# Identity matmuls ahead of every unit of scores: one TensorE filler change in an eight-stage attention and mixture kernel

## What was changed

It adds calls of keep_busy and changes nothing else. No wait, no operand of the computation and no order on another engine changes. Counted over a whole run it adds 33 identity matmuls (66 matmul instructions and 66 weight loads):

- class attention, step -1: one more after units 0, 2, 4 and 6 (4);
- class attention, ahead of scores(6) in steps 0 to 3: two each (8);
- class attention, tail: one more ahead of sums_turned(1, 3) and one more ahead of normed_turned(3) (2);
- strided attention, steps 0 to 3: one ahead of each of scores(0) to scores(3). The last step had two of these four already, so 14 are new; they go into the banks O instead of S;
- strided attention, tail: one more at each of the same two places (2);
- after the experts: 11 instead of 8 (3).

```diff
-            if b < 0 and (u % 2 or not self.by_class):
+            if b < 0:
                 k.keep_busy(pe, self.T[0], 1 if self.by_class else 2)
...
             if b == B - 1 and i == 1:
-                k.keep_busy(pe, self.S[0], 1)
+                k.keep_busy(pe, self.S[0], 2)
...
             if b == B - 1:
-                k.keep_busy(pe, self.S[0], 1)
+                k.keep_busy(pe, self.S[0], 2)
...
-            if self.by_class and now:
+            if now:
                 k.keep_busy(pe, self.O[0], 1)
             scores(0, b)
...
+            if now and not self.by_class:
+                k.keep_busy(pe, self.O[0], 1)
             scores(1, b)
...
                 scores(5, b)
                 if b < 0:
                     self.project_keys(pe, 0, 3)
+                if now:
+                    k.keep_busy(pe, self.O[1], 2)
                 scores(6, b)
...
-                if last:
-                    k.keep_busy(pe, self.S[0], 1)
+                if now:
+                    k.keep_busy(pe, self.O[1], 1)
                 scores(2, b)
...
-                if last:
-                    k.keep_busy(pe, self.S[0], 1)
+                if now:
+                    k.keep_busy(pe, self.O[1], 1)
                 scores(3, b)
...
-            k.keep_busy(pe, l2f.ACC[0], 8)
+            k.keep_busy(pe, l2f.ACC[0], 11)
```

## The program it belongs to

```python
# L1_ffn: 16 heads of width 8, queries and keys from x; two attentions, each over its class of keys
logits = einsum('bqhd,bkhd->bhqk', q * scale, k)
x_pos, x_neg = masked_attn(pos), masked_attn(~pos)     # masked_attn: softmax over the class, times v
out = concatenate([(x_pos[:, :5] + x_neg[:, :5]) / 2, where(pos, x_pos, x_neg)[:, 5:]]) @ W_proj + b_proj
# L2_ffn: eight experts of 64 x 64, top two gated, then decode and layernorm
# L3_xattn: 16 heads of width 8, 512 context keys, head h sees only keys with (s - h) % 4 == 0
scores = where((s_idx - h_idx) % 4 != 0, -inf, einsum('bhtd,bhsd->bhts', q, k) * SCALE)
context = softmax(scores) @ v;  return context @ Wo + bo
```

## Where the time went without the edit

| what | value |
|---|---|
| median of 3 runs | 1122.71 us (1119.2 to 1122.84) |
| profiled execution, its own time | 1126.61 us |
| its span, first to last instruction | 1124.7 us |
| TensorE busy | 953.6 us, 85% |
| VectorE busy | 687.9 us, 61% |
| ScalarE busy | 477.2 us, 42% |
| mean granted TensorE clock | 0.885 |

### One profiled run, no edit

One profiled execution on the slowest core, in us unless ns is written; L12 is line 12 of the kernel. 1 busy time (PEld: TensorE's weight loads), 2 busy tenths in 40 slices (PEclk: granted clock), 3 DMA queues, 4 the chain that ended last, 5 costly groups with the idle time before them and its releaser, 6 DMA issues. The chain is left out here.

```text
span 1124.7 us, 17437 instructions
## 1 busy us (share of the span) xinstructions
PE 953.6 (85%) x6265; PEld 595.3 (53%) x6268; DVE 687.9 (61%) x2640; ACT 477.2 (42%) x1123; POOL 2.5 (0%) x15
## 2 busy tenths in 40 slices
PE   4999999899999999998898897256961199899998
PEld 3666666655666656666555555022420073576646
DVE  3656555666656566565455516999999935545353
ACT  3655555555546465454224435311332225212450
POOL 0000000000000000000000000000000000000000
PEclk9999999999999999999679878587855599866899
DMA  8720000000000000000000000000000000000000
GB/s 240 133 56 2 1 1 1 1 1 1 1 1 1 1 1 1 1 1 1 1 1 1 2 1 2 0 1 1 1 1 0 0 2 1 0 1 1 1 1 20
DMA packets 25478, 13.64 MB, mean 12 GB/s; under 512 B 13097, under 2 KB 23729, under 8 KB 25394
## 3 DMA queue, kind: packets, MB, share of 16 engines
q1 hardware_dynamic: 25394, 12.52, 4.5%
HBM read 11.99 MB, written 0.52 MB: 11 GB/s over the span
## 5 line engine op out<-in xcount | busy, mean ns | idle before, releaser
L443 ACT ACTIVATE wide_probs<-PS,wide_nmax 128x512 f32<-128x512 f32 (+2 forms) x256 | 140.4, 557 | 47.7 <-DVE wide_nmax L368 47.7
L368 DVE TENSOR_REDUCE wide_nmax<-PS 128x2 f32<-128x1024 f32 (+2 forms) x128 | 113.6, 888 | 33.1 <-PE PS L313 23.7
L313 PE MATMUL PS<-wide_kT,wide_qT 64*128 64x512 f32 (+2 forms) x512 | 110.2, 507 | 2.1 <-ACT wide_kT L437 2.1
L326 PE MATMUL PS<-constants,wide_probs 128*128 128x128 f32 x704 | 101.3, 278 | 0.0
L291 PE MATMUL PS<-wide_pT,wide_v 128*64 128x256 f32 (+1 forms) x768 | 90.2, 370 | 0.2 <-DVE wide_v L363 0.2
L326 PEld LDWEIGHTS PS<-constants,wide_probs 128*128 128x128 f32 x704 | 78.0, 141 | 18.6 <-ACT wide_probs L443 12.0
L93 PE MATMUL PS<-constants 128*128 128x256 f32 x260 | 75.9, 427 | 7.3 <-DVEq L98 7.3
L449 ACT COPY wide_pT<-PS 128x512 f32<-128x512 f32 (+2 forms) x128 | 57.7, 451 | 45.3 <-PE PS L326 45.3
L1530 PE MATMUL PS<-w_up_or_diagonal,constants 128*128 128x512 f32 (+2 forms) x44 | 30.6, 788 | 46.0 <-DVE w_up_or_diagonal L1670 46.0
L374 DVE COPY wide_pT<-PS 128x512 f32<-128x512 f32 (+2 forms) x128 | 66.2, 517 | 2.7
L291 PEld LDWEIGHTS PS<-wide_pT,wide_v 128*64 128x64 f32 x768 | 49.7, 136 | 29.3 <-issue 10.6
(11 more groups left out here) (426 smaller groups left out, 1760.0 us busy)
## 6 DMA issues: line engine op xcount, KB each, us to landing
ctx_by_lane<-ctx_dram SPq DMA_DIRECT2D x4, 256.0 KB, 7.7
top_w<-L_ffn_W_dram SPq DMA_DIRECT2D x2, 512.0 KB
constants<-constants_dram SPq DMA_DIRECT2D x1, 679.0 KB, 5.4
x<-x_dram SPq DMA_DIRECT2D x1, 512.0 KB, 4.2
l0x_wq<-L_xattn_Wq_dram SPq DMA_DIRECT2D x1, 512.0 KB, 9.2
l0x_wk<-L_xattn_Wk_dram SPq DMA_DIRECT2D x1, 512.0 KB, 5.4
l0x_wv<-L_xattn_Wv_dram SPq DMA_DIRECT2D x1, 512.0 KB, 6.6
l0x_bv<-L_xattn_bv_dram SPq DMA_DIRECT2D x1, 512.0 KB, 5.4
```

Of the source, the lines that this page charges most:

```text
L313: mm = pe.matmul(PS[:, self.S[qt][h], 0:self.keys(qt)], w.qT[rows, n % 2, qt * P:qt * P + P], w.kT[rows, n % 2, 0:self.keys(qt)], start=Tr ...
L326: mm = pe.transpose(PS[:, self.T[h], kt * P:kt * P + P], w.probs[:, qt, h, kt * P:kt * P + P], ident)
L368: v.tensor_reduce(w.nmax[:, (2 * n + qt) % 4, :], PS[:, self.S[qt][0]:self.S[qt][1] + 1, 0:self.keys(qt)], AX.X, ALU.max, negate=True).the ...
L443: act.activation(w.probs[:, qt, h, 0:self.keys(qt)], PS[:, self.S[qt][h], 0:self.keys(qt)], ACT.Exp, bias=w.nmax[:, (2 * n + qt) % 4, h:h ...
```

## Timing with the edit

The edit saved 1.2% of the run time.

| what | before | after |
|---|---|---|
| median of 4 runs | 1122.78 us (1119.2 to 1128.08) | 1109.76 us (1107.31 to 1113.12) |
| profiled execution, its own time | 1126.61 us | 1107.31 us |
| its span | 1124.7 us | 1105.5 us |
| mean granted TensorE clock | 0.885 | 0.921 |

The ratio is 0.9881, with a 95% interval of 0.9853 to 0.9909: the change makes the kernel 1.2% faster, 13 us. The forecast was 1115.4 us, its own range 1111 to 1119. The time lies inside the range of 8 in 10 and just beyond the forecast's own, where rival 3 stood.

What follows compares the result with a forecast made beforehand. TensorE was taken to set the pace in both attentions, its clock following how much of the array works. The terms sum to -7.3 us, from the median 1122.7 to 1115.4 us, range 1111 to 1119 (8 in 10: 1105 to 1125).

Steps and rivals of the forecast that it cites:

- rival 3: More is lifted than counted: strided step 0 (-3.7) and class step 0's half-clock stretch (3.9); 1108 to 1112 us, chance 0.22.
- The bound and the mechanism: In both attentions TensorE sets the pace; the clock follows how much of the array works, so full-array filler lifts it.
- The price of one identity matmul: On TensorE, one more costs 0.43 us at full clock and 0.85 at half clock where no idle time hides it.
- Step -1 (-5.3): Class attention, four new: units 1 to 4 take 12.8 instead of 19.10 us, units 0 and 6 pay 1.0; net -5.3 us.
- Ahead of scores(6) (-3.2): Class attention, eight new, hidden in idle time: steps 1 and 2 gain 1.58 us each, steps 0 and 3 nothing.
- the +1.7 of the sum: Class tail, two new: partly at half clock, 0.85 us each, so +1.7 us; 0.4 at best.
- After the experts (-2.0): Three new, hidden in 3.59 us idle; the nine behind take 3.9 instead of 6.79 us; -2.0 us, bounds 0 and -2.1.
- Strided attention (+1.1): Fourteen new: 2.6 paid in step 0, 3.0 in steps 1 to 3, 4.5 gained; +1.1 us, bounds -2.6 and +7.0.
- +0.4: Strided tail, two new: one ahead of 0.16 us idle, one ahead of 0.34; cost 0.27 + 0.09, so +0.4 us.
- Rival 1: Filler costs and the clock does not answer, in exposed strided units and step -1: +12.2 us, 1134.9 us, chance 0.13.
- Rival 2: Class step -1 falls to half clock anyway: -5.3 becomes +2.6, total +0.6, 1123.3 us; chance 0.25 together with Rival 4.
- Rival 4: The edit does nothing, idle times on both sides swallow the filler: 1122.7 us; chance 0.25 together with Rival 2.

## Afterwards

### Why the prediction was right or wrong

**The bound and the mechanism: right in the main, too simple as a rule.** Occupied is not enough: 18.34 us without any idle time ran at 1.2 GHz. Full-array work lifts, and the thin filler separates the two: the same places and the same columns, on a quarter of the rows, leave class steps 1 and 2 at their old lengths. Class step 1 took 22.3 to 22.4 us at 1.00 in all seven profiles with matmul filler on all rows ahead of scores(6), and 23.9 to 25.9 at 0.93 or less in the six without it, the thin one among them. Strided step 0 took 14.4 us in all seven profiles with such filler and 16.6 or 16.7 in the five of kernels without new filler there. But the clock does not simply follow the rows: thin filler lifted a part of strided steps 1 and 2, and 16.50 us of class step 3 ran at 1.2 GHz with five full identity matmuls in them. So the rule of the Trainium skill that the prediction weighed, page "TensorE: Matmul & The Clock Gate", section "Why this matters for your kernels", which ties a fall to TensorE standing idle, does not describe this kernel.

**The price of one identity matmul: right at full clock.** 0.43 us at full clock was predicted. In class step 1 with thin filler, where the clock is that of before (0.93), TensorE's busy time rose from 21.68 to 22.54 us for two of the same columns, 0.43 each.

**Step -1 (-5.3): the pieces right, the base wrong.** Units 1 to 4 took 2.55, 3.29, 2.46 and 4.58 us, together 12.9 against 12.8 predicted. But the 19.10 us I set against them came from one profile, and the kernel before mostly runs this step at full clock. The step that failed is "the sum is 12.8, so 6.3 us less". In its place the runs show +0.7 us (24.70 against 23.98) and a ratio of 1.0006 alone. I had a hint: the profiled execution was 3.9 us above the median. I took off those 3.9 us at the end and kept the whole 5.3 as well. A stretch that could explain such a surplus should have been asked whether it was part of it.

**Ahead of scores(6) (-3.2): right in steps 1 and 2, no fixed number in step 3.** Timeline of the kernel after around units 5 to 7 of step 1:

```profile
612.71 0.48 PE L1204 MATMUL PS<-l1f_k,l1f_q 19*128 19x256 f32 x2
...
613.79 1.13 PE L93 MATMUL PS<-constants 128*128 128x256 f32 x4
...
615.17 0.48 PE L1204 MATMUL PS<-l1f_k,l1f_q 19*128 19x256 f32 x2 [0.25 <-DVE l1f_nmax L909]
...
618.05 0.48 PE L1204 MATMUL PS<-l1f_k,l1f_q 19*128 19x256 f32 x2
```

The idle time of 1.31 us is filled but for 0.25, the unit behind takes 2.88 us as predicted, and steps 1 and 2 together lose 3.1. The step that failed is "in step 3 I leave the stretch as it is and count 0": in the first profile of the kernel after it is -6.6 us with the tail (-4.0 against 30.9 us, which step 3 and tail took without this edit in the kernels with step -1 alone and the strided part alone). Three later kernels with the edit took 28.5 us, so -2.4 against 30.9, and the second profile of the kernel after took 37.29, +3.8 against 33.5. The place was like that in step 1, the stretch behind it was longer, and I had priced only its risk, at +0.5. With the tail at full clock its two new matmuls cost 0.1 us (26.94 us, against 26.85 in the kernel with scores(6) alone), not the +1.7 of the sum.

**After the experts (-2.0): right in this profile, not shown in the median.** Timeline of the kernel after:

```profile
957.83 4.91 PE L93 MATMUL PS<-constants 128*128 128x256 f32 x22
...
965.04 4.15 PE L93 MATMUL PS<-constants 128*128 128x256 f32 x18 [2.30 <-DVEq L98]
967.94 2.14 DVE L144 TENSOR_SCALAR y<-x,ln_mv,ln_rstd 128x128 f32<-128x128 f32 x8
969.03 1.43 PE L152 MATMUL PS<-constants,y 128*128 128x128 f32 x8
```

The three are hidden in the idle time, which shrinks from 3.59 to 2.30 us. The nine take 4.15 us instead of 6.79, and the transposes end at 970.46 (969.03 + 1.43), 0.4 us behind VectorE's last rows at 970.08 (967.94 + 2.14). That is the favourable draw: by the other kernels the edit is worth 0 to -2.3, the same bounds as in the prediction. With the experts, which took 2.4 us longer in this profile, the two stages have 72.2 us after and 72.1 before.

**Strided attention (+1.1): wrong sign.** Steps 0 to 2 went from 50.2 to 45.2 us, -5.0, and alone the part gives 0.9951. The step that failed is "in step 0, which I expect to stay at half clock": with its four matmuls it ran at 1.00 and took 14.4 us in every kernel here that has full-row filler in matmul form there (five beside the kernel after, and its second profile). I had made that outcome a rival. Of steps 1 and 2 the kernel after lost every half-clock stretch, others kept one in step 1 (16.84 us at 0.90 in the strided part alone, 18.08 at 0.81 without step -1), so steps 0 to 2 are worth -2.6 to -5.0 us. The strided tail gained nothing, as predicted: step 3 with it took 16.85 us with the tail's two and 16.77 without them, +0.1 where I had +0.4.

**Rival 3** came true in one of its two halves (strided step 0), and in an amount it didn't name (class step 3). Its other half, class step 0, moved by 0.9 us only. **Rival 1** is what thin filler does in strided step 0, +1.7 us, and what class step 3 did in the longest execution of the kernel after. **Rival 2** is what step -1 does to the median, without the clock falling there. **Rival 4** didn't happen.

**On the median** the terms are then +0.7 (step -1), -3.1 and -2.4 to -6.6 (scores(6), the long execution left out), 0 to -2.3 (experts), -2.6 to -5.0 (strided steps 0 to 2), together -7.4 to -16.3 us, against -13.0 (1109.76 from 1122.78) and -16.3 (1105.62 from 1121.92) in the two comparisons. The last strided step is not in this sum; by the profiles it can be anything from +2.1 to -5.4 (next paragraph). My -7.3 was about half of what was measured, with a -5.3 in it that wasn't there. Without that term the sum is -2.0, so that it came within a factor of two is in good part luck: one gain that did not exist stood in for two that I had counted as nothing or as a cost.

**The parts and the whole.** Alone they sum to +0.1 -0.3 -0.5 -0.2 = -0.9%, and the whole gives -1.2% and -1.4%, without step -1 -1.7%. Each of the four is known to 0.2 or 0.3% only, so their sum to some 0.5%, and the gap is not clear of noise. If there is one, a reading that rests on one profile of each is this: strided step 3 with its tail took 22.1 to 22.2 us in the three kernels that change something earlier and leave the strided attention alone, 16.3 in both profiles of before, and 16.8 to 18.4 wherever the strided attention has full-row matmul filler. So a part that shortens the time ahead may move a fall of the clock into an unfilled stretch and lose its gain there. No run tests this. Why the front and the experts moved, by 2 us from profile to profile, stays open.

### What to carry to other kernels

Put full-array filler into the pauses of a stage whose matmuls use few rows, and price it by the stretch behind it: two in a pause of 1.31 us bought 1.6 us in each of two steps, while the last step was 6.6 us shorter in one profile and 3.8 us longer in another of the same kernel. Before you count a slow stretch as a gain, look whether a second profile of the same kernel has it; a profiled time well above the median says that it may not. Believe a gain read from one profile only when the median moves too: the 4.7 us of class step 0 did not, in either of the two comparisons that could have shown them. And price the good end of an unknown clock as carefully as the bad one.

### What the runs showed of the hardware

I had not expected that a fully occupied TensorE stays at 1.2 GHz for a whole step (18.34 of 18.34 us at 0.50) when its scores use 19 rows and its filler 32, beside the projections, transposes and products with v that every step has on all 128. Nor that it can do so with filler on all rows (16.50 of 16.50 us at 0.50, with 5.21 us of identity matmuls in it), so that such filler lifts most stretches and not every one. Nor that float32 transposes of the identity hold the clock at all (22.43 us at 1.00 in class step 1), in some half of the time of the matmuls; in strided step 0 they did so only in part (17.20 us at 0.70 against 14.43 at 1.00). Many half-clock stretches are reproducible (16.65 and 16.66 us, 33.51 and 33.55), but some come and go in the same kernel, such as the 6.4 us of step -1 before and the 10.4 us of class step 3 after; the times of the kernel before over 35 runs spread from 1115.85 to 1125.64 us.
